# Audio tower layer: token products of batch b+2 inside body b, scatters carried into the next body

### Which function is being tuned?

```python
def reference(x, ...):                       # x (8, 750, 256)
    # token layer: three shifted copies of x, 768 -> 256
    x3 = concatenate([x[:, o:o + 744] for o in (0, 3, 6)], axis=-1)
    h = einsum('btd,od->bto', x3, W) + b                    # (8, 744, 256)
    # attention, 16 heads of 16, causal
    z = layernorm(h)
    q, k, v = heads(z @ Wq.T), heads(z @ Wk.T), heads(z @ Wv.T)
    att = softmax(where(causal, q @ k.T / 16 ** 0.5, -inf))
    h = h + (att @ v) @ Wp.T + bp
    # four experts of 256 -> 1024 -> 256, the best two for each token
    xf = layernorm(h)
    gates, idx = softmax(top_k(xf @ wr + br, 2))
    y = gelu(xf @ w1[e] + b1[e]) @ w2[e] + b2[e]
    c = gelu(b1) @ w2 + b2
    return h + sum_k gates * (y[idx] - c[idx] + c.sum(0))
```

### What does the change do?

The token products of a batch are made a batch earlier: the front makes those of batches 0 and 1, and body b those of batch b+2 (bodies 6 and 7 make none). Each tile's 18 products are cut into three parts of six, one part per slot, with the PSUM bank held across them. The split of x for them moves from slots 2 to 8 to slots 36 to 48. The norm, transposes and qk products of the next batch move to earlier slots; the gates and places move three slots later. The twelve scatters of body b's routing are issued in slots 2 to 34 of body b+1; the last body issues both the late ones and its own. In the chain of negated maxima the row reduction comes ahead of maximum 0 and not behind 1, the transpose behind 1 and not 3, the split behind 2 and not 4, and each of its three parts is sent as soon as it is made.

```diff
+TOK_PARTS = 3
+TOK_SLOT = (59, 66, 73, 83, 86, 92)
 def mx_events(first, last):
     for u in range(first, last):
+        g, k = divmod(u, NMX)
+        if g and k == 0:
+            yield "mx_row", g - 1
         yield "mx", u
-        g, k = divmod(u, NMX)
-        if g and k in (1, 3, 4):
-            yield {1: "mx_row", 3: "mx_turn", 4: "mx_neg"}[k], g - 1
+        if g and k in (1, 2):
+            yield {1: "mx_turn", 2: "mx_neg"}[k], g - 1
 def front_events():
     for i in range(NT):
-        yield "tok", i
+        for part in range(TOK_PARTS):
+            yield "tok", (0, i, part)
...
+    yield "x_top_early", 1
+    yield "x_split_early", 1
     for n in range(8):
         yield "qk", n
-        if n in (5, 7):
-            yield "load_stack", n - 5
-            yield "load_stack", n - 4
-    yield from mx_events(0, NMX + LEAD)
+        if n in (3, 5):
+            yield "load_stack", n // 2 - 1
+        if n >= 4:
+            for part in range(TOK_PARTS):
+                yield "tok", (1, n - 4, part)
+    yield "x_load", 2
+    yield "load_stack", 2
+    yield "load_stack", 3
+    yield from mx_events(0, NMX)
+    for i in (4, 5):
+        for part in range(TOK_PARTS):
+            yield "tok", (1, i, part)
+    yield from mx_events(NMX, NMX + LEAD)
 def body_events(first, ahead, last):
...
-        if not last:
-            put(11 + 2 * i, "tok", i)
         if not first:
-            put(23 + 2 * i, "proj", i)
+            put(27 + 2 * i, "proj", i)
+        if ahead:
+            for part in range(TOK_PARTS):
+                put(TOK_SLOT[i] + part, "tok", (1, i, part))
...
-        for p, s in enumerate((64, 65, 66, 67, 68, 69, 70, 71)):
+        for p, s in enumerate((67, 68, 69, 70, 71, 72, 73, 74)):
             put(s, "place", p)
-        for i, s in enumerate((72, 74, 77, 79, 82, 85, 87, 90, 92, 95, 98, 101)):
-            put(72 + 2 * i if last else s, "scatter", i)
+        for i, s in enumerate((2, 5, 8, 12, 15, 18, 21, 23, 26, 28, 31, 34)):
+            put(s, "late_scatter", i)
+            if last:
+                put(75 + 2 * i, "scatter", i)
...
-        for p in range(2 * KC):
-            put(2 + 2 * p, "x", p)
-        put(22, "norm", 0)
+        if ahead:
+            for p in range(2 * KC):
+                put(36 + 4 * p, "x", p)
+            put(53, "x_load", 2)
+        put(1, "norm", 0)
         for i in range(NT):
-            put(24 + 2 * i, "xn", i)
-        for n, s in enumerate((30, 32, 35, 36)):
+            put(11 + i, "xn", i)
+        for n, s in enumerate((14, 15, 17, 18)):
             put(s, "turn", n)
...
-        put(53, "h1_store", 0)
-        for n in range(4):
-            put(38 + 3 * n, "qk", n)
-            put(59 + 3 * n, "qk", n + 4)
-        put(51, "load_stack", 0)
-        put(72, "load_stack", 1)
-        put(35, "x_load", 1)
+        put(35, "h1_store", 0)
+        for n, s in enumerate((21, 25, 29, 33, 38, 42, 46, 50)):
+            put(s, "qk", n)
+        put(41, "load_stack", 0)
+        put(62, "load_stack", 1)
...
                     if kind == "mx_neg":
-                        sp.wait_ge(neg_split, b * (4 * NG) + 4 * (n + 1))
                         for t in range(NPART):
+                            sp.wait_ge(neg_split, b * (4 * NG) + 4 * n + (1, 3, 4)[t])
                             sp.dma_start(qst[n % NG][ROWS + t:ROWS + t + 1, :, :] ...
...
+                    if kind == "x_top_early":        # ScalarE; VectorE then makes the lower part
+                        for c in range(KC):
+                            act.activation(xp[0][:, c, :], xraw[:, c, :], ACT.Copy).then_inc(x_top, 1)
```

More of the change, by code:

```diff
@@ L114, in pv_events, with body_events @@
     yield NST * (g + 1) + PV_LAG + 1, ("pv_copy", g)
-def body_events(first, last):
+def body_events(first, ahead, last):
     beside = {}
@@ L143, in body_events @@
         put(19, "late_stack", NG - 1)
-        put(36, "norm2", 0)
-        for i, s in enumerate((39, 40, 42, 43, 45, 46)):
+        put(39, "norm2", 0)
+        for i, s in enumerate((41, 42, 44, 45, 47, 48)):
             put(s, "scale2", i)
-        put(42, "h2_store", 0)
+        put(44, "h2_store", 0)
         for p in range(GATE_STEPS):
-            put(47 + p, "gate", p)
-        put(61, "count", 0)
-        for p, s in enumerate((64, 65, 66, 67, 68, 69, 70, 71)):
+            put(50 + p, "gate", p)
+        put(64, "count", 0)
+        for p, s in enumerate((67, 68, 69, 70, 71, 72, 73, 74)):
             put(s, "place", p)
-        for i, s in enumerate((72, 74, 77, 79, 82, 85, 87, 90, 92, 95, 98, 101)):
-            put(72 + 2 * i if last else s, "scatter", i)
+        for i, s in enumerate((2, 5, 8, 12, 15, 18, 21, 23, 26, 28, 31, 34)):
+            put(s, "late_scatter", i)
+            if last:
+                put(75 + 2 * i, "scatter", i)
     for g, s in ((0, 45), (1, 60), (2, 86)):
@@ L170, in body_events @@
     if not last:
-        for p in range(2 * KC):
-            put(2 + 2 * p, "x", p)
-        put(22, "norm", 0)
+        if ahead:
[3 more added lines that the diff above has]
+        put(1, "norm", 0)
         for i in range(NT):
-            put(24 + 2 * i, "xn", i)
-        for n, s in enumerate((30, 32, 35, 36)):
+            put(11 + i, "xn", i)
+        for n, s in enumerate((14, 15, 17, 18)):
             put(s, "turn", n)
-        for p, s in enumerate((35, 36, 37)):
+        for p, s in enumerate((17, 18, 19)):
             put(s, "bias", p)
-        put(53, "h1_store", 0)
-        for n in range(4):
-            put(38 + 3 * n, "qk", n)
-            put(59 + 3 * n, "qk", n + 4)
-        put(51, "load_stack", 0)
-        put(72, "load_stack", 1)
-        put(35, "x_load", 1)
+        put(35, "h1_store", 0)
[3 more added lines that the diff above has]
+        put(62, "load_stack", 1)
     else:
@@ L192, in body_events @@
         put(30, "early_consts", 0)
-        put(74, "early_table", 0)
+        put(77, "early_table", 0)
         put(50, "small_load", 0)
@@ L234, in bank_table @@
     table, used = {}, [0]
+    open_bank = [None]
     def emit(events, b, a):
         for kind, n in events:
-            if kind in HOLDERS:
+            if kind == "tok" and n[2]:
+                table[kind, b, a, n] = open_bank[0]
+                if n[2] == TOK_PARTS - 1:
+                    open_bank[0] = None
+            elif kind in HOLDERS:
                 table[kind, b, a, n] = used[0] % PAB
+                assert open_bank[0] != used[0] % PAB
+                if kind == "tok":
+                    open_bank[0] = used[0] % PAB
                 used[0] += 1
@@ L254, in over_batches @@
     for b in range(NB):
-        emit(bank_in_turn(body_events(b == 0, b == NB - 1)), b, b + 1)
+        emit(bank_in_turn(body_events(b == 0, b + 2 < NB, b == NB - 1)), b, b + 1)
 TILE, TB = 384, 3
@@ L672, in emit @@
                         c, step = divmod(n, 2)
+                        t = a + 1 if a else 0
                         if n == 0:
-                            pool.wait_ge(x_loaded, (a + 1) * (16 * KC))
-                            if a:
-                                pool.wait_ge(tok_full, a * NT)
+                            pool.wait_ge(x_loaded, (t + 1) * (16 * KC))
+                            if t:
+                                pool.wait_ge(tok_full, t * NT)
                         if step == 0:
@@ L680, in emit @@
                         else:
-                            pool.wait_ge(x_top, a * KC + c + 1)
+                            pool.wait_ge(x_top, t * KC + c + 1)
                             pool.tensor_tensor(xp[1][:, c, :], xraw[:, c, :], xp[0][:, c, :].bitcast(fp32),
@@ L702, in emit @@
                         pool.tensor_tensor(shift2[:, :], shift2[:, :], rstd2[:, :], ALU.mult).then_inc(rstd2_ready, 1)
-                    if kind == "scatter":
+                    if kind == "scatter" or kind == "late_scatter" and b >= 2:
+                        routed = b if kind == "scatter" else b - 1
                         if n == 0:
-                            pool.wait_ge(xrow_ready, b * NT)
-                            pool.wait_ge(place_step, b * PLACE_STEPS)
+                            pool.wait_ge(xrow_ready, routed * NT)
+                            pool.wait_ge(place_step, routed * PLACE_STEPS)
                         k, i = divmod(n, NT)
@@ L872, in emit @@
                             act.dma_start(xraw[:, c, :], xT[a + n, 128 * c:128 * c + 128, :]).then_inc(x_loaded, 16)
+                    if kind == "x_top_early":
+                        act.wait_ge(x_loaded, (n + 1) * (16 * KC))
+                        act.wait_ge(tok_full, n * NT)
+                        for c in range(KC):
+                            act.activation(xp[0][:, c, :], xraw[:, c, :], ACT.Copy).then_inc(x_top, 1)
                     if kind == "xn":
@@ L1025, in emit @@
                         pab = pabs[bank_at[held, b, a, at]]
[L1026 to L1034, removed]
+                    if kind == "x_split_early":
```

(32 more changed lines are left out.)

### What did one profiled run look like?

One profiled execution on the slowest core, in us unless ns is written; L12 is line 12 of the kernel. 1 busy time (PEld: TensorE's weight loads), 2 busy tenths in 40 slices (PEclk: granted clock), 3 DMA queues, 4 the chain that ended last, 5 costly groups with the idle time before them and its releaser, 6 DMA issues.

```text
span 1685.5 us, 33288 instructions
## 1 busy us (share of the span) xinstructions
PE 1500.6 (89%) x10648; PEld 1172.7 (70%) x10648; DVE 1063.0 (63%) x3397; ACT 746.1 (44%) x1560; POOL 833.9 (49%) x928
## 2 busy tenths in 40 slices
PE   6698998898898898887988878899999999999997
PEld 5375575564564654653754436889999999999997
DVE  3466778588478588586686752755555565555553
ACT  1126646455365365364465452433333333333332
POOL 5315435645545555457357342365555545445444
PEclk9679999999799899999999878999999999999999
DMA  3624546636536447455456783455555555564561
GB/s 112 159 50 114 143 110 168 148 103 172 127 106 172 119 124 174 116 153 146 113 143 160 227 233 115 146 177 199 184 203 177 171 204 175 167 207 161 166 207 31
DMA packets 167548, 256.24 MB, mean 152 GB/s; under 512 B 31060, under 2 KB 98574, under 8 KB 167376
## 3 DMA queue, kind: packets, MB, share of 16 engines
q1 hardware_dynamic: 108816, 166.66, 34.3%
q10 hardware_dynamic: 34944, 50.34, 10.3%
q0 software_dynamic: 23616, 37.12, 7.8%
HBM read 173.92 MB, written 75.29 MB: 148 GB/s over the span
## 4 chain that ended last, share of the span: by engine, by line
PE 59%; issue 13%; DVE 10%; POOL 6%; DMA 5%; ACT 4%; SPq 3%; ACTq 0%; DVEq 0%; POOLq 0%
PE yb L1556 14%; PE l1b L1540 14%; PE pab L1376 9%; PE pvb L1488 7%; PE mxb L1444 6%; PE stb L1463 5%; POOL xs L708 3%; DVE unused L1065 3%; DMA qst<-negp 2%; PE pab L1424 2%; DMA spare<-spare 1%; PE rb L1505 1%; ACT hf L974 1%; DVE mxp L1068 1%; ACT parts L941 1%
## 5 line engine op out<-in xcount | busy, mean ns | idle before, releaser
L867 ACT ACTIVATE prob<-stb 124x496 f32<-124x496 f32 (+2 forms) x832 | 398.1, 505 | 380.4 <-PE stb L1463 362.0
L1065 DVE CUSTOM_DVE_ANT_0 unused<-mxb,mask_row 124x372 bf16<-124x372 f32 (+4 forms) x768 | 352.1, 483 | 76.4 <-PE mxb L1444 73.6
L1444 PE MATMUL mxb<-kst,qst 96*124 96x372 bf16 (+4 forms) x1024 | 308.2, 334 | 60.9 <-DVE mxp L1065 36.9
L1556 PE MATMUL yb<-w2p,hp 128*128 x2448 | 334.3, 282 | 12.6 <-DVE yo L1331 12.6
L1540 PE MATMUL l1b<-x2T,w1s 128*128 128x384 f32 x1632 | 338.5, 343 | 1.2 <-DVE x2T L1285 1.2
L1463 PE MATMUL stb<-qst,kst 99*124 99x372 bf16 (+4 forms) x1024 | 306.3, 333 | 36.3 <-DMA qst<-negp 17.9
L1556 PEld LDWEIGHTS yb<-w2p,hp 128*128 128x128 f32 x2448 | 319.7, 189 | 23.2 <-issue 23.1
L974 ACT ACTIVATE hf<-l1b,b1c 128x384 f32<-128x384 f32 x272 | 158.1, 581 | 345.8 <-PE l1b L1540 340.5
L1540 PEld LDWEIGHTS l1b<-x2T,w1s 128*128 128x128 f32 x1632 | 276.4, 190 | 1.6 <-DVE x2T L1285 1.6
L719 POOL TENSOR_SCALAR_AFFINE_SELECT prob<-prob 124x496 f32<-124x496 f32 x192 | 118.3, 624 | 283.1 <-ACT prob L867 282.2
L1317 DVE CAST hp<-hf 128x384 fp32r<-128x384 f32 x272 | 106.4, 391 | 231.6 <-ACT hf L974 226.1
(11 more groups left out here) (182 smaller groups left out, 1553.4 us busy)
## 6 DMA issues: line engine op xcount, KB each, us to landing
w1s<-ws SPq DMA_DIRECT2D x34, 2048.0 KB, 8.9
qk_s<-parts SPq DMA_DIRECT2D x64, 279.0 KB, 4.0
xg<-xs SPq DMA_DIRECT2D x34, 396.0 KB, 8.0
kst<-qk_s SPq DMA_DIRECT2D x32, 279.0 KB, 3.8
qst<-qk_s SPq DMA_DIRECT2D x32, 279.0 KB, 5.3
wraw<-in_w_all ACTq DMA_DIRECT2D x32, 256.0 KB, 3.9
ws<-whi ACTq DMA_DIRECT2D x32, 256.0 KB
ws<-wlo ACTq DMA_DIRECT2D x32, 256.0 KB
```

The costliest lines, as they stand in the source:

```text
L867: act.activation(dst, src, ACT.Exp, scale=DH ** -0.5).then_inc(exp_done, 1)
L1065: done = dve.tensor_tensor_reduce(out=unused[:, n % 2, e * w:(e + 1) * w], in0=src, in1=mask_row[:, T - w:T], scale=1.0, scalar=-3.0e38, o ...
L1444: done = nc.tensor.matmul(out, qst[g % NG][0:ROWS, h + e, TT * i:TT * i + TT], kst[g % NG][0:ROWS, h + e, k0:k0 + w], start=True, stop=True)
L1556: done = nc.tensor.matmul(yb[i][:, 0:D], hp[x][:, n % HPB, 128 * i:128 * i + 128], w2p[w][:, bass.ds(owners[t], 1), m, :], start=(m == 0 a ...
```

### How long did it take before?

| | |
|---|---|
| time, median of 3 | 1686.62 us (1682.33 to 1688.77) |
| profiled execution | 1687.18 us, span 1685.5 us |
| TensorE busy | 1500.6 us, 89% of the span |
| VectorE busy | 1063.0 us, 63% |
| ScalarE busy | 746.1 us, 44% |
| GpSimd busy | 833.9 us, 49% |
| mean granted TensorE clock | 0.95 |

### What was expected?

TensorE was taken to set the pace early in each body and starve late. Of a 14 us ceiling a body about 5 us was expected, over six bodies 30 us, giving 1657 us, range 1628 to 1692 us.

### What happened to the run time?

Change in run time: +2.3%.

The changed kernel takes 1725.25 us (1722.35 to 1730.72) against 1684.48 us in the same comparison: ratio 1.0231, 95% interval 1.0197 to 1.0265. It is 41 us slower; I had forecast 1657 us. The span of the profiled execution is 1721.5 us.

The account below looks back on a forecast made before the run.

Parts of the forecast that it names:

- The early part would get 10 us shorter: Attention bodies' full early slots: 14.7 us of token products leave, about 4.7 us of qk products come, so 10 us shorter.
- The late part would hold most of the 10 us it got, and its clock would rise: Bodies' late slots: 7.3 us of idle TensorE time holds most of 10 us added; full clock saves 6.7 us.
- the ceiling: Most that an attention body could gain: 10 - 2.7 + 6.7 = 14 us, of which about a third, 5 us, was expected.
- the 2.57 us wait: TensorE's wait for the negated maxima, counted by the prediction as idle time in the late part of a body.
- The maxima two sooner would halve their wait: In the attention bodies, maxima two slots earlier should halve TensorE's 2.57 us wait for the negated maxima.
- The front is paid back by body 6: The front makes one more batch of token products; body 6, which has none, wins that time back.
- The way to the other side: Early scatters delay GpSimd's masks and qk parts, 4.4 us once or twice a body; about 1700 us; slower had 0.18.

### Why was the prediction wrong?

The forecast was 1657 us; the kernel took 1725.25 us, 2.3% slower than before.

**Main cause.** The change puts twelve scatters into slots 2 to 34 and takes the token products out of them. In body 3 (counted from 0; it begins at 440.3 us before and at 451.3 us after) GpSimd then had 40.4 us of work in the first 39 slots and fell behind: a split of a weight piece placed beside slot 26 started 7.1 us after that slot began. ScalarE has the store of that piece at slot 29. It stood there for 6.2 us (33.5 us in six waits over the run), exponentials queued behind it, and TensorE ran dry, with its clock down to 0.85 in slots 26 to 39. With only that store moved to slot 40 the kernel took 1705.41 us, and those slots took 16.9 us for 22.9. With all scatters back in their own body it took 1699.85 us. So of the 41 us the scatters' place accounts for 25, and 20 vanish without touching the scatters. This is the loss in the first seven bodies, 17.1 us between the traces, and it outweighs what the change gained there. The front (7.6 us more) and the last body (10.1 us more) lost as much again, and no run of the changed kernel takes either away.

**The early part would get 10 us shorter: this step failed.** I took TensorE's busy time there (10.00 of 10 us) for the limit and its removal for a gain. Over the first seven bodies slots 0 to 39 took 363.4 us for 362.5, though in each of them 14.7 us of token products had left and about 4.7 us of qk products had come. The token products had been covering waits of other engines: VectorE's stand for the sums at the reciprocal (3.8 us before, 4.4 us after, in body 3) now shows as 3.33 us of idle TensorE. GpSimd's scatters need their time in either case. The time spent waiting for maxima in the whole run doubled, 45.1 to 90.7 us. With the scatters back home slots 0 to 39 did shrink, by 37 us over seven bodies and so by 5 us each; slots 13 to 26 of body 3 still had 3.6 us of idle time in 18.5 us. That the cover is what was lost is read from the traces; no run moved the token products alone.

**The late part would hold most of the 10 us it got, and its clock would rise: half right.** In body 3 slots 78 to 104 fell from 27.9 to 24.9 us, and the clock rose from 0.82 to 1.00. But over the six bodies that hold moved products, slots 39 to 104 took 412.3 us for 394.6, 3 us more a body, where the ceiling had 4 us less (10 - 7.3 - 6.7). With the scatters back in them it was 422.6 us, 4.7 us more a body. So most of the added work was held, and the gain by the clock did not come on top. The larger gain there is the scatters' leaving alone: the kernel before with nothing but the scatters moved took 19.5 us for slots 78 to 104 of body 3 and 1669.18 us in all, 0.9912 of before.

**The rows behind both steps were cut askew.** I read a body from 327 to 447 us, but body 2 runs from 317.7 to 440.4 us. So some 6.6 of the last 10 us counted as late part (437 to 447 us, clock 0.66) are the next body's first slots, and so is the 2.57 us wait at 440.35 us. That is where the clock was won back: slots 0 to 13 of body 3 went from 16.8 us at 0.81 to 12.5 us at 1.00.

**The maxima two sooner would halve their wait: right or better.** The waits of score products for the negated maxima, 17.9 us in eight, are gone. With the scatters put back beside the late slots 0.5 us was left, so the sooner maxima do it without the scatters' leaving; the scatters' leaving alone brought it to 5.7 us in five. At 2.2 us a body this was a small term.

**The front is paid back by body 6: failed.** The first score product came 7.6 us later. Body 6, which has no token products now, took 116.5 us for 115.9: it has the same two stalls as the bodies before it. With the scatters home it took 113.0 us, so 2.8 us were paid back there. Nothing had been said of the last body, and it grew by 10.1 us: there GpSimd was idle for 8.45 us ahead of one scatter, 3.47 before, and the values' products waited 10.1 us for a mask on GpSimd. That stayed with the scatters back in their own body (9.12 us and 10.7 us). What makes it is open; it was not tried by itself. With the scatters home the front and the last body (8.1 + 9.6 us) are more than the whole 11.1 us between the profiled spans; the seven bodies together took 814.4 us for 820.4.

**The way to the other side** that the prediction named had the right suspect, scatters early on GpSimd, but as a wait of TensorE for masks, at 1700 us and with a chance of 0.18. The mask waits all but vanished from bodies 0 to 6 (over the whole run 22.4 us in fifteen before and 10.5 us in two after, 10.1 of it in the last body). It was a queue two engines away that turned it into time.

The Trainium skill (GPSIMD Engine Reference, section Key points) puts VectorE about twice as fast as GpSimd in elementwise work. The trace agrees: the lower part of x takes 1794 ns on GpSimd and 936 ns on VectorE, which makes it for one batch of the changed front.

**Cutting a tile in thirds was not in my sum at all.** I wrote that no TensorE work is removed, and saw none added. At full clock six token products between slots now hold TensorE for 0.85 us up to the next score product (the median; 0.80 to 0.91), three times for a tile, 2.55 us; the 18 in one piece had held it for 2.29 us. That is about 0.26 us a tile and 1.6 us a batch, an estimate from the traces, not tried by itself.

### What carries over to other kernels?

A stretch where the matrix engine is 100% busy may be covering other engines' waits: before you move work out of it, list what each other engine has to do in that stretch and whether it fits in the shorter time. When a helper engine falls behind its slots, look for the first engine whose queue asks it for something not urgent, and ask later there. Two changes can clash, so that the pair costs more than the parts together: try each alone, as here the scatters alone gave 0.9912 of the time before and everything but the scatters 1.0086, while the bundle gave 1.0231.

### What did the runs show of the hardware?

First, GpSimd stood idle ahead of the 16th scatter of the run and of nearly every fifteenth one from there, with no releaser in the profile. Counted over all 96 scatters, twelve a batch, in us of idle time:

| scatter | 16th | 31st | 46th | 61st | 76th | 91st |
|---|---|---|---|---|---|---|
| before | 4.31 | 6.10 | 5.88 | 2.14 | 3.47 | 6.27 |
| changed | 4.37 | 0.96 | 2.20 | 0.21 | 8.45 | 6.25 |
| changed, scatters in their own body | 4.22 | 3.84 | 2.88 | 0.94 | 9.12 | 6.41 |

Inside a dozen all others followed after 0.2 to 0.3 us, but for one after 0.6 us. The 61st is the first of its dozen, and little stands out there: other dozens of the kernel before begin with 1.7 to 1.8 us, save the last body's two. In the kernel before the gap at the 16th stands just ahead of the mask for which TensorE waited 4.41 us. The 16th of the changed kernel, at 468.26 us, lies in body 3, and body 4 has only the 0.96 us; slots 13 to 39 took 42.0 us in the one and 42.8 us in the other, so the early part was as slow without the long gap. The 76th is the fourth scatter of the last body's own:

```profile
1024.91 1.35 POOL L738 DMA_INDIRECT xs<-xrow,place  x1 [0.30 <-issue]
1034.70 1.35 POOL L738 DMA_INDIRECT xs<-xrow,place  x1 [8.45 <-issue]
1036.35 1.35 POOL L738 DMA_INDIRECT xs<-xrow,place  x1 [0.30 <-issue]
```

A dozen scatters therefore costs 12 x 1.38 us, and most dozens a longer gap besides; the gap's reason, and what sets its length, aren't shown here.

Second, the same products take longer in pieces, at a granted clock of 1.00 in both. One tile of before from 460.99 to the next score product at 463.28 us:

```profile
460.99 2.45 PE L1376 MATMUL pab<-tokw,xp 128*124 128x260 f32 x18
463.28 0.37 PE L1463 MATMUL stb<-qst,kst 99*124 99x496 bf16 x1
```

A third of a tile after, from 553.61 to 554.51 us:

```profile
553.61 1.06 PE L1419 MATMUL pab<-tokw,xp 128*124 128x260 f32 x6
554.51 0.32 PE L1510 MATMUL stb<-qst,kst 99*124 99x372 bf16 x1
```

That is 0.127 us a product against 0.150 us. This third is one of the slowest: the median one of the bodies, 0.85 us, gives 0.142 us a product. Why isn't shown.

Third, an idle time of TensorE was followed by a lower clock. Around the 3.33 us in body 3 of the changed kernel:

```profile
464.00:466.00 2.00, 0.19 (x1) 0.00 (x0) 0.00 (x0) 1.03 (x2) 0.00 (x0) 1.00 0.95 254
466.00:468.00 2.00, 0.47 (x3) 0.48 (x3) 1.86 (x6) 0.00 (x0) 0.00 (x0) 0.59 0.56 199
468.00:470.00 2.00, 2.00 (x12) 1.71 (x12) 1.74 (x14) 1.37 (x4) 1.38 (x1) 0.50 0.02 6
```

It stayed at 0.50 of full speed, the lower of the two levels (1.2 GHz), to 472 us and was back at 1.00 (2.4 GHz) from 474 us on. Over slots 13 to 26 the mean was 0.82 with 14.60 us of TensorE busy; at full clock that work is about 14.60 x 0.82 = 12.0 us by estimate, so the gap cost some 2.6 us more than itself.
